# Selective scan: C in SBUF, its product with the states shared by two engines, and two buffers of states

## The chip, the cores and the metric

The kernel runs on one core of one Trainium2 chip. Its time is the device time of one execution in microseconds (us), and the median of the runs counts. Engines are named as in the profile: PE is TensorE's multiplier and PEld its weight load, DVE is VectorE, ACT is ScalarE, POOL is GpSimd, SP is SyncE, which only issues transfers here.

## The reference

The program is a decoder of two blocks on x of shape 4 x 512 x 256. The change touches one layer of the second block, a selective scan with 512 channels and 16 states per channel:

```python
dbc = xc @ W_xp
dtr, Bs, Cs = jnp.split(dbc, [DT_RANK, DT_RANK + N], axis=-1)
dt = jax.nn.softplus(dtr @ W_dt + b_dt)
dA = jnp.exp(dt[..., None] * A)
dBx = (dt * xc)[..., None] * Bs[:, :, None, :]
def step(h, inp):
    h = dA_t * h + dBx_t
    y = jnp.einsum('bdn,bn->bd', h, C_t)
...
y = (y + xc * D_skip) * jax.nn.silu(z)
```

So for each of the 16 states there are four things: a decay dA, an input dBx, a recurrence h along time, and a product of h with C that is summed over the states.

## The kernel before

`scan_channels` holds the 512 channels as 4 chunks (CC) of 128 partitions with time (T = 512) along the free dimension, so one tensor of a state is 128 x 2048. It goes through the 4 sequences (B) in a loop, and inside each through the 16 states (NS), one **turn** per state. Every engine has its own program, and semaphores alone order them. Counters start at START = 1 or FREE = 2 where a buffer is free at first. The buffers of a turn come in pairs, k = turn mod 2, except the states h, of which there is one.

What the engines do in turn t:

- ScalarE (L2420 to L2446): copies B's row, spread over the partitions, from PSUM to SBUF (`Bs`, L2429), makes the decays dA as four exponentials (L2433), and copies the selection matrix of turn t + 2 (`picked`, L2423) once C of turn t has been spread.
- GpSimd (L2371 to L2378): dBx = dtx * Bs (L2377), 128 x 2048, Bs broadcast over the four chunks. It waits for Bs and for the scan of turn t - 2, which frees the buffer.
- VectorE (L2497 to L2510): the scan h = dA * h + dBx over 2048 elements (L2503), then hC = h * C for all four chunks with C read from PSUM (L2509). The scan waits for dA, dBx and the preceding hC.
- TensorE (L2547 to L2590): spreads the rows of B and C over 128 partitions into PSUM (`spread`, L2552) and adds hC into four PSUM banks by a product with the identity (`add_up`, L2556), eight matmul records a turn.

Ahead of the turns of a sequence stand a projection, a convolution (buffers `xp` and `conv`), softplus and the skip term; behind them gating (L2513) and the output projection (L2596). At the end of a sequence the four engines meet (`sequence_end`, L2345). Behind the scan layer comes a wave stage (`waves`) in which VectorE and GpSimd work at the same time on tensors of 128 x 1024 (L2699 to L2704 on GpSimd, L2719 to L2735 on VectorE); the change doesn't touch it.

Of the kernel before, what the change touches and what calls it, by code (L numbers as in the profile page):

```python
# [23 lines left out]
P = 128  # L24
# [2236 lines left out]
def scan_channels(nc, c, xa):  # L2261
# [6 lines left out]
    with Scope(nc, "scan") as s:  # L2268
# [9 lines left out]
        wout = s.sb("wout", [P, CC, D])  # L2278
        b_out = s.sb("bout", [P, D])
        pick = s.sb("pick", [LOW + DBC, NS, 2, P])  # L2280
        xp = s.sb("xp", [P, 2, T])
        conv = s.sb("conv", [P, 2, T])
        xc = s.sb("xc", [P, CC, T])
        zs = s.sb("zs", [P, CC, T])
        whole = s.sb("whole", [LOW + DBC, T], F32R)
# [4 lines left out]
        dtx = s.sb("dtx", [P, CC, T])  # L2290
        picked = s.sb("picked", [LOW + DBC, 2, 2, P], F32R)
        Bs = s.sb("Bs", [P, 2, T])
        dA = s.sb("dA", [P, 2, CC, T])
        dBx = s.sb("dBx", [P, 2, CC, T])
        h = s.sb("h", [P, CC, T])
        hC = s.sb("hC", [P, 2, CC, T])
        e1, e2 = dA[:, 0], dBx[:, 0]
        gated = dBx[:, 1]
        y_ps = [s.ps(f"y{k}", [P, T]) for k in range(CC)]
        B_ps = [s.ps(f"B{k}", [P, T]) for k in range(2)]  # L2300
# [27 lines left out]
        dBx_ready = s.sem("dBx_ready")  # L2328
        scanned = s.sem("scanned")
        hC_ready = s.sem("hC_ready")  # L2330
        summed = s.sem("summed")
        gated_ready = s.sem("gated_ready")
        out_ready = s.sem("out_ready")
# [7 lines left out]
        WORKERS = 4  # L2341
        START = 1
        FREE = 2

        def sequence_end(eng, b):  # L2345
            eng.drain().then_inc(meet, 1)
# [10 lines left out]
        @block.gpsimd  # L2357
        def _(pool):
            pool.wait_ge(loaded, LOADS)
            nc.gpsimd.tensor_tensor(xa[:], xa[:], b_out[:].unsqueeze(1).broadcast_to([P, NT, D]), ALU.add  # L2360
                                    ).then_inc(ready0, 1)
            with pool.Fori(0, B) as b:

                pool.wait_ge(dt_ready, b + 1)
                pool.sem_inc(passed, 1)
                for k in range(2):
                    last = nc.gpsimd.memset(dA[:, k, :, 0:1], 0.0)
                last.then_inc(zero_ready, 1)
                pool.wait_ge(dtx_ready, b + 1)
                pool.sem_inc(passed, 1)  # L2370
                with pool.Fori(0, NS // 2) as i:  # L2371
                    for k in range(2):
                        turn = b * NS + i * 2
                        pool.wait_ge(B_ready, turn + (k + 1 + START))

                        pool.wait_ge(scanned, turn + (k + FREE - 1))
                        nc.gpsimd.tensor_tensor(dBx[:, k], dtx[:], Bs[:, k, :].unsqueeze(1).broadcast_to([P, CC, T]),  # L2377
                                                ALU.mult).then_inc(dBx_ready, 1)  # L2378
                sequence_end(pool, b)

        @block.scalar
        def _(act):
            act.wait_ge(loaded, LOADS)
            nc.scalar.activation(neg_a[:], neg_a[:], ACT.Exp).then_inc(ready0, 1)
            with act.Fori(0, B) as b:
                chain = Chain(act, act_a, per=1)
                chain.start(b)
                for m in range(CC):
                    act.wait_ge(proj_ready, b * (2 * CC) + (m + 1))
                    if m >= 2:  # L2390
                        act.wait_ge(conv_ready, b * CC + (m - 1))
                    nc.scalar.activation(xp[:, m % 2, :], y_ps[m][:], ACT.Identity, bias=b_in[:, m:m + 1]
                                         ).then_inc(xp_ready, 1)
                    if m >= 1:
                        act.wait_ge(conv_ready, b * CC + m)
                        nc.scalar.activation(xc[:, m - 1, :], conv[:, (m - 1) % 2, :], ACT.Silu, bias=conv_b[:, m - 1:m]
                                             ).then_inc(xc_ready, 1)
                act.wait_ge(conv_ready, b * CC + CC)
                nc.scalar.activation(xc[:, CC - 1, :], conv[:, (CC - 1) % 2, :], ACT.Silu, bias=conv_b[:, CC - 1:CC]
                                     ).then_inc(xc_ready, 1)  # L2400
                for m in range(CC):
                    act.wait_ge(proj_ready, b * (2 * CC) + (CC + m + 1))
                    nc.scalar.activation(zs[:, m, :], y_ps[m][:], ACT.Silu, bias=b_in[:, CC + m:CC + m + 1]
                                         ).then_inc(z_ready, 1)
                act.wait_ge(dbc_ready, b + 1)
                nc.scalar.activation(low_rank[:], B_ps[0][0:RANK, :], ACT.Copy).then_inc(rank_ready, 1)
                nc.scalar.activation(whole[:], B_ps[0][0:LOW + DBC, :], ACT.Copy).then_inc(whole_ready, 1)
                for m in range(CC):
                    act.wait_ge(step_ready, b * CC + (m + 1))
                    last = nc.scalar.activation(v[:, m, :], y_ps[m][:], ACT.Identity, bias=b_dt[:, m:m + 1])  # L2410

                last.then_inc(v_ready, 1)
                act.wait_ge(v_ready, b + 1)
                chain.link(nc.scalar.activation(e1, v[:], ACT.Abs))
                nc.scalar.activation(e1, e1, ACT.Exp, scale=-1.0).then_inc(exp_ready, 1)
                act.wait_ge(w_ready, b + 1)
                nc.scalar.activation(dt[:], e2, ACT.Ln).then_inc(log_ready, 1)
                chain.close()

                def pick_rows(k, n, sync):  # L2420
                    if sync is not None:
                        act.wait_ge(C_spread, sync + (1 + START))
                    nc.scalar.activation(picked[:, k], pick[:, ds(n, 1)].rearrange("p a e q -> p (a e) q"), ACT.Copy  # L2423
                                         ).then_inc(pick_ready, 1)

                def spread_and_decay(k, n, turn):
                    act.wait_ge(B_spread, turn + (1 + START))
                    act.wait_ge(dBx_ready, turn + (FREE - 1))
                    nc.scalar.activation(Bs[:, k, :], B_ps[k][:], ACT.Copy).then_inc(B_ready, 1)  # L2429
                    act.wait_ge(scanned, turn + (FREE - 1))  # L2430
                    act.sem_inc(passed, 1)
                    for m in range(CC):
                        last = nc.scalar.activation(dA[:, k, m, 1:], dt[:, m, 1:], ACT.Exp, scale=neg_a[:, m, ds(n, 1)])  # L2433
                    last.then_inc(dA_ready, 1)

                pick_rows(0, 0, None)
                pick_rows(1, 1, None)
                act.wait_ge(dt_ready, b + 1)
                act.sem_inc(passed, 1)
                with act.Fori(0, NS // 2 - 1) as i:  # L2440
                    for k in range(2):
                        turn = b * NS + i * 2 + k
                        spread_and_decay(k, i * 2 + k, turn)
                        pick_rows(k, i * 2 + (k + 2), turn)
                for k in range(2):
                    spread_and_decay(k, NS - 2 + k, b * NS + (NS - 2 + k))  # L2446
                sequence_end(act, b)

        @block.vector
        def _(dve):  # L2450
# [5 lines left out]
            with dve.Fori(0, B) as b:  # L2456
# [40 lines left out]
                with dve.Fori(0, NS // 2) as i:  # L2497
                    for k in range(2):
                        turn = b * NS + i * 2
                        dve.wait_ge(dA_ready, turn + (k + 1))  # L2500
                        dve.wait_ge(dBx_ready, turn + (k + FREE + 1))
                        dve.wait_ge(hC_ready, turn + (k + START))
                        nc.vector.tensor_tensor_scan(flat(h[:]), flat(dA[:, k]), flat(dBx[:, k]), 0.0, ALU.mult, ALU.add  # L2503
                                                     ).then_inc(scanned, 1)
                        dve.wait_ge(scanned, turn + (k + 1 + FREE))
                        dve.wait_ge(C_spread, turn + (k + 1 + START))

                        dve.wait_ge(summed, b * (NS + 1) + i * 2 + (k + START))
                        nc.vector.tensor_tensor(hC[:, k], h[:], C_ps[k][:].unsqueeze(1).broadcast_to([P, CC, T]), ALU.mult  # L2509
                                                ).then_inc(hC_ready, 1)  # L2510
                dve.wait_ge(summed, b * (NS + 1) + (NS + 1 + START))
                for m in range(CC):
# [8 lines left out]

        @block.tensor
        def _(pe):
            pe.sem_inc(dBx_ready, FREE)
            for sem in (B_ready, hC_ready, B_spread, C_spread, summed):
                pe.sem_inc(sem, START)
            pe.wait_ge(loaded, LOADS)
            with pe.Fori(0, B) as b:
# [35 lines left out]
                pe.wait_ge(skip_ready, b + 1)  # L2564
                add_up(1, True)
                pe.wait_ge(B_ready, b * NS + START)
                pe.wait_ge(hC_ready, b * NS + START)
                spread(0, 1, b * NS + 1)
                spread(1, 1, b * NS + 1)
                pe.wait_ge(B_ready, b * NS + (1 + START))  # L2570
# [1 line left out]

                def step(turn, k, last):

                    pe.wait_ge(hC_ready, turn + START)
                    spread(1, 1 - k, turn + 1)
                    if not last:
                        pe.wait_ge(B_ready, turn + (1 + START))
                        spread(0, k, turn + 2)
                    add_up(1 - k, False)  # L2580

                with pe.Fori(0, NS // 2 - 2) as i:
# [3 lines left out]
                step(b * NS + (NS - 2), 0, True)  # L2586
                end = b * NS + (NS - 2)
                for k in range(2):
                    pe.wait_ge(hC_ready, end + (k + 1 + START))
                    add_up(k, False)  # L2590
                pe.wait_ge(gated_ready, b + 1)
                for t in range(TB):
# [691 lines left out]
```

## Time and profile before

| | |
|---|---|
| median of 3 runs | 6544.83 us (6544.52 to 6545.0) |
| the profiled execution | 6534.31 us |
| its span | 6532.5 us |
| busy: PE, DVE, ACT, POOL | 5463.3, 3143.3, 2197.9, 844.1 us |
| mean granted clock of TensorE | 0.894 of full speed |

The busy times are over the whole program of six layers. The selective scan's turns lie between 3840 and 4605 us of the span, in four stretches of about 150 us, one per sequence. Times in the rows below are microseconds from the span's start unless marked ns.

### The profile page before, as it was taken

The numbers are of one execution on the slowest core, as the hardware profiler recorded it, in microseconds if no ns is written. First come the engines' busy times: TensorE is split into PE (matmuls) and PEld (weight loads), VectorE is DVE, ScalarE is ACT, GpSimd is POOL, SyncE is SP. The second block draws the span as 40 slices with busy tenths as digits, with TensorE's granted clock in tenths as the row PEclk, the third lists the DMA queues.
The fourth block names the chain that finished last, engine by engine and source line by source line (L and its number), as shares of the span: only waits on it lengthen the run. The fifth ranks groups of instructions, "written<-read, shape, count | busy, mean of one in ns | idle before, by whom it ended". The sixth has DMA issues, their size and how long they took to land. (4 is left out here: it accounts for less than half of the span.)

```text
span 6532.5 us, 123300 instructions
## 1 busy us (share of the span) xinstructions
PE 5463.3 (84%) x54266; PEld 3187.5 (49%) x54266; DVE 3143.3 (48%) x5666; ACT 2197.9 (34%) x3449; POOL 844.1 (13%) x516
## 2 busy tenths in 40 slices
PE   7766677599999999999899945655369999998899
PEld 3455565456666666666444422222233333335667
DVE  6522322255555555555000167888556666656321
ACT  6522222144444444443111144334124444442110
POOL 0112212211111011000000033343310000000000
PEclk9877877799999999999999978888679999998985
DMA  2301100000000000000100000000000000000100
GB/s 101 121 30 33 33 28 26 30 13 8 23 8 8 23 8 18 8 8 1 72 0 0 0 24 0 0 0 0 4 33 1 11 1 11 1 1 26 66 26 13
DMA packets 34817, 133.87 MB, mean 20 GB/s; under 512 B 6040, under 2 KB 9120, under 8 KB 27568
## 3 DMA queue, kind: packets, MB, share of 16 engines
q1 hardware_dynamic: 34336, 126.62, 5.4%
q8 instruction: 403, 6.60, 0.4%
q14 instruction: 78, 0.64, 0.0%
HBM read 99.35 MB, written 27.26 MB: 19 GB/s over the span
## 5 line engine op out<-in xcount | busy, mean ns | idle before, releaser
L1417 DVE CUSTOM_DVE_ANT_0 ma_prob<-ma_ring,ma_mask 128x400 f32<-128x400 f32 (+1 forms) x1024 | 527.4, 572 | 263.1 <-PE ma_ring L1521 263.1
L1859 DVE TENSOR_REDUCE fa_part<-fa_ring 128x1 f32<-128x512 f32 x768 | 490.1, 686 | 225.2 <-PE fa_ring L1993 153.9
L1815 ACT ACTIVATE fa_prob<-fa_ring 128x512 f32<-128x512 f32 (+1 forms) x832 | 440.5, 600 | 442.2 <-PE fa_ring L1993 359.1
L1973 PE MATMUL fa_ring<-fa_K,fa_Q 32*128 32x512 f32 (+1 forms) x2048 | 534.8, 541 | 2.1
L1430 DVE COPY ma_PT<-ma_ring 128x512 f32<-128x512 f32 x512 | 342.0, 689 | 287.3 <-PE ma_ring L1531 286.9
L1531 PE MATMUL ma_ring<-ident,ma_prob 128*128 128x128 f32 (+1 forms) x3328 | 462.2, 280 | 6.7 <-ACT ma_prob L1376 6.7
L1993 PE MATMUL fa_ring<-fa_Qm,fa_K 32*128 32x512 f32 (+1 forms) x1664 | 467.1, 628 | 0.8 <-DVE fa_Qm L1876 0.8
L1545 PE MATMUL ma_pv<-ma_PT,ma_V 128*64 128x256 f32 (+1 forms) x3328 | 457.8, 393 | 0.0
L2184 PE MATMUL ffn_mid<-ffn_hid,ffn_h 128*128 128x512 f32 x1024 | 441.5, 593 | 9.7 <-DVE ffn_hid L2150 6.3
L1531 PEld LDWEIGHTS ma_ring<-ident,ma_prob 128*128 128x128 f32 (+1 forms) x3328 | 357.1, 141 | 163.6 <-issue 105.1
L2503 DVE TENSOR_TENSOR_SCAN scan_h<-scan_dA,scan_dBx 128x2048 f32<-128x2048 f32 x64 | 407.7, 6370 | 26.4 <-POOL scan_dBx L2377 20.2
L1521 PE MATMUL ma_ring<-ma_K,ma_Q 64*128 64x400 f32 (+1 forms) x2048 | 415.9, 524 | 0.0
L1376 ACT ACTIVATE ma_prob<-ma_prob,ma_neg 128x1601 f32<-128x1601 f32 x256 | 414.6, 1620 | 0.0
L1382 ACT ACTIVATE ma_PT<-ma_ring 128x512 f32<-128x512 f32 (+1 forms) x320 | 189.9, 593 | 482.5 <-PE ma_ring L1531 482.5
L1343 POOL TENSOR_SCALAR ma_diag<-ident,ma_rtotal 128x128 f32<-128x128 f32 x256 | 149.7, 602 | 1536.4 <-DVE ma_rtotal L1435 1536.4
L2556 PE MATMUL scan_y<-scan_hC,ident 128*128 128x512 f32 x544 | 313.4, 730 | 26.2 <-DVE scan_hC L2509 26.2
L1973 PEld LDWEIGHTS fa_ring<-fa_K,fa_Q 32*128 32x128 f32 x2048 | 211.0, 184 | 245.9 <-DVE fa_part L1859 150.5
L1545 PEld LDWEIGHTS ma_pv<-ma_PT,ma_V 128*64 128x64 f32 (+1 forms) x3328 | 198.9, 136 | 264.3 <-issue 178.7
L2377 POOL TENSOR_TENSOR scan_dBx<-scan_dtx,scan_Bs 128x2048 f32<-128x2048 f32 x64 | 290.2, 4537 | 256.1 <-DVE scan_h L2503 246.0
L2184 PEld LDWEIGHTS ffn_mid<-ffn_hid,ffn_h 128*128 128x128 f32 x1024 | 193.9, 190 | 257.3 <-issue 247.8
L886 DVE TENSOR_TENSOR gd_c_X<-gd_c_X,gd_c_lev_w 128x512 f32<-128x512 f32 x48 | 33.0, 688 | 505.4 <-PE gd_c_lev_w L1002 505.4
L1521 PEld LDWEIGHTS ma_ring<-ma_K,ma_Q 64*128 64x128 f32 x2048 | 177.3, 187 | 151.1 <-issue 70.8
(400 smaller groups left out, 8710.2 us busy)
## 6 DMA issues: line engine op xcount, KB each, us to landing
gd_rows<-gp_tile SPq DMA_DIRECT2D x16, 1024.0 KB, 4.2
gd_c_vg<-gd_rows SPq DMA_DIRECT2D x16, 1024.0 KB
moe_own_w<-in_moe_w SPq DMA_DIRECT2D x14, 1024.0 KB
ma_w<-in_ma_w SPq DMA_DIRECT2D x32, 384.0 KB, 3.1
gd_rows<-gp_gate SPq DMA_DIRECT2D x16, 512.0 KB, 5.0
gd_c_qk<-gd_rows SPq DMA_DIRECT2D x16, 512.0 KB
ffn_h<-in_ffn_h SPq DMA_DIRECT2D x2, 4096.0 KB, 27.9
ma_ctxT<-in_ctxT SPq DMA_DIRECT2D x4, 1601.0 KB
```

The source lines that it names most:

```text
L1376: nc.scalar.activation(rows, rows, ACT.Exp, bias=neg[:, t, h:h + 1], scale=SCALE, accum_out=total[:, t, h:h + 1]).then_inc(exp_ready, 1)
L1417: nc.vector.tensor_tensor_reduce(prob[:, u % 2, t, h, k0:k0 + width], bank("S", u, t, n, h)[:, 0:width], mask[:, b % 2, half * 2 + t, k0:k ...
L1430: nc.vector.tensor_copy(PT[0:n, (u * KT + kt) % NPT, :, :], bank("T", u, kt)[0:n, :].rearrange("p (h q) -> p h q", h=2)).then_inc(dve_take ...
L1521: nc.tensor.matmul(bank("S", u, t, n, h)[:, 0:width], Q[rows, q % 2, q0:q0 + P], K[rows, q % 2, k0:k0 + width], start=True, stop=True).the ...
L1531: last = nc.tensor.transpose(bank("T", u, kt)[0:n, h * QH + t * P:h * QH + (t + 1) * P], prob[:, u % 2, t, h, kt * P:kt * P + n], c.ident[:])
L1545: last = nc.tensor.matmul(pv[u % 2][cols, 0:QH], V[0:n, q % 2, kt, cols], PT[0:n, (u * KT + kt) % NPT, h, :], start=(kt == 0), stop=(kt == ...
L1815: nc.scalar.activation(prob[0:n, (u * KT + kt) % PROBS, j, :], bank("scores", u, kt, j)[0:n, :], ACT.Exp, scale=SCALE).then_inc(p_ready, 1)
L1859: ins = nc.vector.tensor_reduce(part[:, t, j, n:n + 1], src[:], AX, ALU.max)
L1973: last = nc.tensor.matmul(bank("chunk", u, i)[:, at * w:(at + 1) * w], Q[rows, b % 2, g, tile * P:(tile + 1) * P], K[rows, b % 2, g, k0:k0 ...
L1993: nc.tensor.matmul(bank("scores", u, kt, j)[0:n, :], K[rows, b % 2, g, kt * P:kt * P + n], Qm[rows, u % 2, :], start=True, stop=True).then ...
L2184: last = nc.tensor.matmul(mid[m % 2][:], w[n][:, k, m * P:(m + 1) * P], hid[e][:, k, :], start=(k == 0), stop=(k == MH - 1))
L2503: nc.vector.tensor_tensor_scan(flat(h[:]), flat(dA[:, k]), flat(dBx[:, k]), 0.0, ALU.mult, ALU.add).then_inc(scanned, 1)
```

## The change

C's spread row is copied from PSUM to SBUF (`Cs`) by ScalarE. The product h * C is split: VectorE does the first two chunks (OURS = 2), GpSimd the other two, each from SBUF. h gets a second buffer, so that the scan of a turn may start while h of the turn before is still read; the scan waits for GpSimd's product of two turns ago. GpSimd's program becomes: dBx of turns 0 and 1, then in each turn the half product of that turn and dBx two turns on. TensorE spreads the next C when ScalarE has copied the last one, and adds up when both halves are there. The convolution's buffers move into the second h.

```diff
-        xp = s.sb("xp", [P, 2, T])
-        conv = s.sb("conv", [P, 2, T])
+        Cs = s.sb("Cs", [P, 2, T])
-        h = s.sb("h", [P, CC, T])
+        h = s.sb("h", [P, 2, CC, T])
+        xp, conv = h[:, 1, 0:2], h[:, 1, 2:4]
+        OURS = CC // 2
...
 (GpSimd)
-                with pool.Fori(0, NS // 2) as i:
+                def inputs(k, turn):
+                    pool.wait_ge(B_ready, turn + (1 + START))
+                    pool.wait_ge(scanned, turn + (FREE - 1))
+                    nc.gpsimd.tensor_tensor(dBx[:, k], dtx[:], Bs[:, k, :].unsqueeze(1).broadcast_to([P, CC, T]),
+                                            ALU.mult).then_inc(dBx_ready, 1)
+                def outputs(k, turn, summed_at):
+                    pool.wait_ge(scanned, turn + (1 + FREE))
+                    pool.wait_ge(C_ready, turn + (1 + START))
+                    pool.wait_ge(summed, summed_at)
+                    nc.gpsimd.tensor_tensor(hC[:, k, OURS:], h[:, k, OURS:], Cs[:, k, :].unsqueeze(1).broadcast_to([P, CC - OURS, T]),
+                                            ALU.mult).then_inc(hC_pool, 1)
+                for k in range(2):
+                    inputs(k, b * NS + k)
+                with pool.Fori(0, NS // 2 - 1) as i:
                     for k in range(2):
...
+                        outputs(k, b * NS + i * 2 + k, b * (NS + 1) + i * 2 + (k + START))
+                        inputs(k, b * NS + i * 2 + (k + 2))
+                for k in range(2):
+                    outputs(k, b * NS + (NS - 2 + k), b * (NS + 1) + (NS - 2 + k + START))
...
 (ScalarE; behind spread_and_decay of a turn, ahead of pick_rows)
+                def take_c(k, turn):
+                    act.wait_ge(C_spread, turn + (1 + START))
+                    act.wait_ge(hC_ready, turn + (FREE - 1))
+                    act.wait_ge(hC_pool, turn + (FREE - 1))
+                    nc.scalar.activation(Cs[:, k, :], C_ps[k][:], ACT.Copy).then_inc(C_ready, 1)
...
 (VectorE)
-                        dve.wait_ge(hC_ready, turn + (k + START))
-                        nc.vector.tensor_tensor_scan(flat(h[:]), flat(dA[:, k]), flat(dBx[:, k]), 0.0, ALU.mult, ALU.add
+                        dve.wait_ge(hC_ready, turn + (k + FREE))
+                        dve.wait_ge(hC_pool, turn + (k + FREE - 1))
+                        nc.vector.tensor_tensor_scan(flat(h[:, k]), flat(dA[:, k]), flat(dBx[:, k]), 0.0, ALU.mult, ALU.add
                                                      ).then_inc(scanned, 1)
-                        dve.wait_ge(C_spread, turn + (k + 1 + START))
+                        dve.wait_ge(C_ready, turn + (k + 1 + START))
-                        nc.vector.tensor_tensor(hC[:, k], h[:], C_ps[k][:].unsqueeze(1).broadcast_to([P, CC, T]), ALU.mult
+                        nc.vector.tensor_tensor(hC[:, k, 0:OURS], h[:, k, 0:OURS], Cs[:, k, :].unsqueeze(1).broadcast_to([P, OURS, T]), ALU.mult
                                                 ).then_inc(hC_ready, 1)
...
 (TensorE, step)
-                    pe.wait_ge(hC_ready, turn + START)
+                    pe.wait_ge(C_ready, turn + START)
                     spread(1, 1 - k, turn + 1)
                     if not last:
                         pe.wait_ge(B_ready, turn + (1 + START))
                         spread(0, k, turn + 2)
+                    pe.wait_ge(hC_ready, turn + FREE)
+                    pe.wait_ge(hC_pool, turn + FREE)
                     add_up(1 - k, False)
```

## Rows read from the trace of the kernel before

**Rows 1.** Busy time of each engine in the first sequence's turns, with TensorE's granted clock:

```profile
core 0: us, PE busy (x) PEld busy (x) DVE busy (x) ACT busy (x) POOL busy (x), PEclk, DMA share, GB/s
3845.60:3988.91 143.31, 78.12 (x147) 34.13 (x147) 138.51 (x32) 57.04 (x90) 68.00 (x15) 0.81 0.00 0
```

**Rows 2.** Instructions of single lines: count, ns min/median/max, first and last start:

```profile
L2503 DVE TENSOR_TENSOR_SCAN scan_h<-scan_dA,scan_dBx x64: 4425/6342/8719, 3845.6 to 4595.6; 128x2048 f32<-128x2048 f32 x64
...
L2509 DVE TENSOR_TENSOR scan_hC<-scan_h,scan_C x64: 2286/2287/2290, 3854.6 to 4600.2; 128x2048 f32<-128x2048 f32 x64
...
L2493 DVE TENSOR_TENSOR scan_dtx<-scan_dt,scan_xc x4: 2291/2292/2293, 3838.2 to 4451.8; 128x2048 f32<-128x2048 f32 x4
```

**Rows 3.** Timeline, first turns: start, us, engine, line, operation [idle before <-releaser]:

```profile
3841.06 8.98 POOL L2377 TENSOR_TENSOR scan_dBx<-scan_dtx,scan_Bs 128x2048 f32<-128x2048 f32 x2 [2.55 <-DVE scan_dtx L2493]
...
3845.61 8.70 DVE L2503 TENSOR_TENSOR_SCAN scan_h<-scan_dA,scan_dBx 128x2048 f32<-128x2048 f32 x1 [5.08 <-POOL scan_dBx L2377]
...
3854.40 4.54 POOL L2377 TENSOR_TENSOR scan_dBx<-scan_dtx,scan_Bs 128x2048 f32<-128x2048 f32 x1 [4.36 <-DVE scan_h L2503]
...
3854.60 2.29 DVE L2509 TENSOR_TENSOR scan_hC<-scan_h,scan_C 128x2048 f32<-128x2048 f32 x1 [0.29 <-DVE scan_h L2503]
3856.99 6.22 DVE L2503 TENSOR_TENSOR_SCAN scan_h<-scan_dA,scan_dBx 128x2048 f32<-128x2048 f32 x1
...
3858.12 5.55 PE L2556 MATMUL scan_y<-scan_hC,ident 128*128 128x512 f32 x8
...
3863.34 2.29 DVE L2509 TENSOR_TENSOR scan_hC<-scan_h,scan_C 128x2048 f32<-128x2048 f32 x1
3863.36 4.54 POOL L2377 TENSOR_TENSOR scan_dBx<-scan_dtx,scan_Bs 128x2048 f32<-128x2048 f32 x1 [4.43 <-DVE scan_h L2503]
...
3865.73 6.46 DVE L2503 TENSOR_TENSOR_SCAN scan_h<-scan_dA,scan_dBx 128x2048 f32<-128x2048 f32 x1
...
3865.78 0.47 PE L2552 MATMUL scan_C<-scan_parts,scan_picked 112*128 112x512 f32 x1 [2.10 <-DVE scan_hC L2509]
...
3866.32 3.60 PE L2556 MATMUL scan_y<-scan_hC,ident 128*128 128x512 f32 x8
...
3872.27 4.53 POOL L2377 TENSOR_TENSOR scan_dBx<-scan_dtx,scan_Bs 128x2048 f32<-128x2048 f32 x1 [4.36 <-DVE scan_h L2503]
```

**Rows 4.** Timeline of VectorE, the end of the first sequence's turns:

```profile
3979.68 2.29 DVE L2509 TENSOR_TENSOR scan_hC<-scan_h,scan_C 128x2048 f32<-128x2048 f32 x1 [0.28 <-DVE scan_h L2503]
3982.07 4.42 DVE L2503 TENSOR_TENSOR_SCAN scan_h<-scan_dA,scan_dBx 128x2048 f32<-128x2048 f32 x1
3986.62 2.29 DVE L2509 TENSOR_TENSOR scan_hC<-scan_h,scan_C 128x2048 f32<-128x2048 f32 x1
```

**Rows 5.** Waits in the turns: who waited for whom, us, times, longest:

```profile
POOL scan_dBx L2377 <- DVE scan_h L2503: 246.0, 56, 4.4
```

**Rows 6.** Timeline of the wave stage, VectorE and GpSimd, two sequences:

```profile
4663.78 2.53 POOL L2703 TENSOR_TENSOR wave_kdv<-wave_f,wave_d 128x1024 f32<-128x1024 f32 x1 [0.21 <-POOL wave_f L2700]
4664.15 3.24 DVE L2721 SCALAR_TENSOR_TENSOR wave_angle<-wave_turns,wave_up 128x1024 f32<-128x1024 f32 x1
...
4666.39 2.76 POOL L2704 TENSOR_TENSOR wave_d<-wave_up 128x1024 f32<-128x1024 f32 x1
4667.43 2.80 DVE L2723 SCALAR_TENSOR_TENSOR wave_angle<-wave_turns,wave_angle 128x1024 f32<-128x1024 f32 x1
...
4670.87 1.22 DVE L2727 TENSOR_TENSOR wave_s<-wave_up 128x1024 f32<-128x1024 f32 x1
...
4696.17 1.94 DVE L2721 SCALAR_TENSOR_TENSOR wave_angle<-wave_turns,wave_up 128x1024 f32<-128x1024 f32 x1
4697.25 3.06 POOL L2703 TENSOR_TENSOR wave_kdv<-wave_f,wave_d 128x1024 f32<-128x1024 f32 x1 [0.21 <-POOL wave_f L2700]
```

**Rows 7.** Line group of GpSimd at 128 x 1024: count, busy us, mean ns, idle before:

```profile
L793 POOL TENSOR_TENSOR gd_c_og<-gd_c_og,gd_c_rstd 128x1024 f32<-128x1024 f32 x16 | 36.8, 2300 | 2.4 <-DVE gd_c_rstd L925 2.4
```

**Rows 8.** Line groups of ScalarE in the scan stage:

```profile
L2429 ACT ACTIVATE scan_Bs<-scan_B 128x512 f32<-128x512 f32 x64 | 38.0, 593 | 5.7 <-PE scan_B L2552 5.3
...
L2423 ACT ACTIVATE scan_picked<-scan_pick 112x256 fp32r x56 | 23.3, 415 | 33.0 <-PE scan_C L2552 33.0
```

More of the change, by code:

```diff
@@ L2330, in scan_channels @@
         hC_ready = s.sem("hC_ready")
+        hC_pool = s.sem("hC_pool")
+        C_ready = s.sem("C_ready")
         summed = s.sem("summed")
@@ L2370, in _ @@
                 pool.sem_inc(passed, 1)
-                with pool.Fori(0, NS // 2) as i:
-                    for k in range(2):
[L2373 to L2378, printed above, removed]
+                def inputs(k, turn):
[12 more added lines that the diff above has]
+                with pool.Fori(0, NS // 2 - 1) as i:
+                    for k in range(2):
+                        outputs(k, b * NS + i * 2 + k, b * (NS + 1) + i * 2 + (k + START))
+                        inputs(k, b * NS + i * 2 + (k + 2))
+                for k in range(2):
+                    outputs(k, b * NS + (NS - 2 + k), b * (NS + 1) + (NS - 2 + k + START))
                 sequence_end(pool, b)
@@ L2418, in _, with pick_rows @@
                 chain.close()
-                def pick_rows(k, n, sync):
-                    if sync is not None:
-                        act.wait_ge(C_spread, sync + (1 + START))
+                def take_c(k, turn):
[3 more added lines that the diff above has]
+                    nc.scalar.activation(Cs[:, k, :], C_ps[k][:], ACT.Copy).then_inc(C_ready, 1)
+                def pick_rows(k, n):
                     nc.scalar.activation(picked[:, k], pick[:, ds(n, 1)].rearrange("p a e q -> p (a e) q"), ACT.Copy
@@ L2434, in spread_and_decay @@
                     last.then_inc(dA_ready, 1)
-                pick_rows(0, 0, None)
-                pick_rows(1, 1, None)
+                pick_rows(0, 0)
+                pick_rows(1, 1)
                 act.wait_ge(dt_ready, b + 1)
@@ L2443, in _ @@
                         spread_and_decay(k, i * 2 + k, turn)
-                        pick_rows(k, i * 2 + (k + 2), turn)
+                        take_c(k, turn)
+                        pick_rows(k, i * 2 + (k + 2))
                 for k in range(2):
                     spread_and_decay(k, NS - 2 + k, b * NS + (NS - 2 + k))
+                    take_c(k, b * NS + (NS - 2 + k))
                 sequence_end(act, b)
@@ L2523, in _ @@
         def _(pe):
-            pe.sem_inc(dBx_ready, FREE)
-            for sem in (B_ready, hC_ready, B_spread, C_spread, summed):
+            for sem in (dBx_ready, hC_ready, hC_pool):
+                pe.sem_inc(sem, FREE)
+            for sem in (B_ready, C_ready, B_spread, C_spread, summed):
                 pe.sem_inc(sem, START)
@@ L2566, in _ @@
                 pe.wait_ge(B_ready, b * NS + START)
-                pe.wait_ge(hC_ready, b * NS + START)
+                pe.wait_ge(C_ready, b * NS + START)
                 spread(0, 1, b * NS + 1)
@@ L2588, in _ @@
                 for k in range(2):
-                    pe.wait_ge(hC_ready, end + (k + 1 + START))
+                    pe.wait_ge(hC_ready, end + (k + 1 + FREE))
+                    pe.wait_ge(hC_pool, end + (k + 1 + FREE))
                     add_up(k, False)
```

## The prediction

> **What bounds the kernel now.** I began at the page. The selective scan lies around slices 23 to 28, where no engine is at nine tenths, so the bound there is not one busy engine. [Rows 1] give that stretch: in 143.31 us of the first sequence VectorE is busy 138.51, GpSimd 68.00, ScalarE 57.04, TensorE 78.12. VectorE looks like the bound, and a busy time alone would say: take work off it.
>
> [Rows 2] warn against that. The 64 scans L2503 have one shape and one amount of work, yet take 4425 ns at least, 6342 in the median and 8719 at most; the product with C (L2509) always takes 2286 to 2290. Something stretches the scan and leaves the product alone. The timeline [rows 3] shows what. The scan that starts at 3845.61 runs 8.70 us to 3854.31; GpSimd's pair of products ends at 41.06 + 8.98 = 3850.04, and the scan ends 4.27 us later. The next starts at 3856.99, GpSimd ends at 3858.94, the scan at 3863.21: 4.27 later again. The one after: 3867.90 and 3872.19, 4.29. The last scan of a sequence [rows 4] has no GpSimd beside it and takes 4.42. So a scan makes no progress while a GpSimd product of two SBUF tensors runs; it takes its own 4.27 us after that has ended. The product with C reads h from SBUF and C from PSUM, and lies beside GpSimd at its full speed.
>
> Hence a turn is GpSimd's product plus the scan: 0.12 us from the scan's end to GpSimd's start + 4.54 + 4.27 = 8.93. From 3854.40 to 3872.27 [rows 3] two turns take 17.87, half of which is 8.93. The product with C (2.29) lies wholly inside GpSimd's 4.54: **it costs the turn nothing now.** The waits [rows 5] fit: GpSimd's product has waited 246.0 us, in 56 waits of at most 4.4, and each time for the scan.
>
> Is the exclusion special to the scan, or to GpSimd being first? [Rows 6], the wave stage behind the scan, say no to both. VectorE's two-input operation L2721 (128x1024, SBUF) starts at 4664.15, GpSimd ends at 4666.31, and L2721 ends at 4667.39, 1.08 later; alone such an operation takes 1.22 (L2727). GpSimd's next (4666.39) ends at 4669.15, 1.76 after L2721; VectorE's L2723 ends at 4670.23, 1.08 after that. They go strictly in turn, and the one that waits goes next. In the second sequence GpSimd's L2703 starts while VectorE runs: VectorE ends at 4698.11, L2703 at 4700.31, 2.20 later. So GpSimd is held by VectorE as well.
>
> **The change, part by part.** Name for turn t: I(t) GpSimd's product dBx, S(t) the scan, V(t) VectorE's half of the product with C, G(t) GpSimd's half. GpSimd's order becomes G(t), I(t+2); VectorE's stays S(t), V(t).
>
> Removed: VectorE's 2.29 us per turn, which was covered by I. Gain: nothing.
>
> Added, V: 128x1024. Moving C to SBUF does not make it faster per element: an SBUF pair of 2048 takes 2292 (L2493) against 2287 with C in PSUM [rows 2]. But it is now a two-SBUF-input operation and loses its cover: 1.08 us in turn [rows 6], 1.22 at an idle GpSimd.
>
> Added, G: no row has it. It has I's form (a full tensor times one broadcast over the chunks) at half size: 4.54/2 = 2.27. L793 at 128x1024 takes 2.30 [rows 7]; L2703, released by VectorE, 2.20; the subtraction of two slices of one tensor, L2704, 1.76 [rows 6]. I take 2.20, the row with two different inputs, multiplied, at this size and in this situation; the ends are 1.76 and 2.30. All of it is new time in the exclusive sequence. I itself, when released, I put at 4.54 less the same 0.07: 4.47.
>
> Sum. All four now exclude one another, and nothing is left to lie beside them. Two orders are possible, by who starts first at the scan's end. Now GpSimd starts 0.09 us after it in one parity of turn and 0.15 in the other, VectorE 0.29 and 0.13 [rows 3]: a tie in the second. If VectorE leads once, the order is V, G, S, I, somebody always stands waiting, and so it stays: 1.08 + 2.20 + 4.27 + 4.47 = 12.02 a turn. If GpSimd always leads: 0.15 + 2.27 + 1.08 + 4.47 + 4.27 = 12.24.
>
> A sequence from the end of its first scan to the end of its last product now takes 3988.91 - 3854.31 = 134.6 us [rows 3, 4]. VectorE leading: the first turn has no I in it, 0.13 + 1.22 + 2.20 + 4.27 = 7.8; 14 turns of 12.02 are 168.3; the last pair 0.13 + 1.22 + 2.20 = 3.6: 179.7, or 45.1 more. GpSimd leading: 14 x 12.24 = 171.4; then 2.42 + 1.08 + 4.27 and 2.42 + 1.08: 182.7, or 48.1 more. Four sequences: **+180** or **+192** us.
>
> The profiled execution is 6534.3 us (span 6532.5), 10.5 under the median of the runs, 6544.8. On its own time the sum is 6714 (or 6726); on the median, 6725 (or 6737).
>
> A handover may have a price that these rows hold only in part. From row to row VectorE's 1.08 and 4.27 are below their lone times (1.22, 4.42), so a handover costs it nothing; GpSimd's 2.20 is also below 2.27. I charge nothing. The Trainium skill, "SBUF — State Buffer", section "A bandwidth-pool intuition that's wrong (but worth ruling out)", has the loser blocked until VectorE's end and about 115 ns more. By that, an estimate, two handovers to GpSimd a turn would add 0.23 us, some 15 us in 64 turns, and the time would be 6740.
>
> Edits that I cost at nothing, with their cover. ScalarE's copy of C: 64 of about 593 ns as the copies of B [rows 8]; ScalarE has 57 busy of 143 us [rows 1], 64 x 0.59 = 38 us if that cover were gone. It waits for both halves of turn t-2; queued behind it are the next pick of rows, the copy of B and the decays, all needed a turn later. GpSimd's new waits (scan, copied C, summed): behind them stands I(t+2), which waits for the same scan anyway. VectorE's new wait for G(t-2) before S(t): GpSimd does G(t-2) before I(t), and S(t) needs I(t) in any case. TensorE waits for two halves before adding up; its adding takes 5.55 or 3.60 us [rows 3] and is due two turns on, so there are over 12 us for it. The copied C frees its PSUM bank sooner, so the next spread is earlier. The convolution's buffers move into the second h, written only after the convolution of the same sequence: no wait. No DMA is moved; SP's queue is untouched.
>
> **The rivals.**
> 1. *V is not excluded* and lies beside GpSimd as the product does now. Then a turn is 0.15 + 2.27 + 4.47 + 4.27 = 11.2, or 2.2 more; 14 x 2.2 less 0.5 at the end (0.15 + 2.2 + 4.27 + 0.15 + 2.27 = 9.0 for 134.6 - 14 x 8.93 = 9.6) is some 30.5, four times that 122: 6667. Against it: L2721 and L2723, also two SBUF inputs on VectorE, were held [rows 6].
> 2. *Faster: two engines that run truly side by side* once GpSimd comes second or the pieces are short. It decides at the scan's end: if G proceeds while S(t+1) runs, GpSimd alone sets the turn, 0.15 + 2.27 + 4.47 = 6.9, or 2.0 less: 14 x 2.0 x 4 = 112 less, 6433. For it: VectorE's own work is only 4.42 + 1.22. Against it: 60 scans lost every microsecond that GpSimd ran beside them [rows 2], and L2703 was held when it came second [rows 6].
> 3. *The copy of C comes late*, and pick, spread and copy stand in the turn: 0.42 (L2423) + 0.47 + 0.59 [rows 3, 8], 1.5 x 64 = 95 more: 6820. Against it: the bank's two turns of slack.
> 4. *The change does nothing*, because G falls where both engines idle. The turn of 8.93 has only 0.12 idle [rows 3]; G is 2.2.
>
> **How the numbers follow.** The exclusive sum has 0.87 (VectorE leading 0.5, GpSimd leading 0.37), rival 1 0.05, rival 2 0.03, rival 3 0.04, rival 4 0.01. I forecast 6725. G at its low end, 1.76, gives 28 less, 6697; a tenth of a microsecond at each of four handovers gives 26 more, 6751, and 6760 with GpSimd leading and less than that. The range 6690 to 6760 leaves out rivals 1 to 4, 0.13 in all. Faster than by 0.2% (13 us, about what a measurement of this kernel can tell from no change) is rival 2, 0.03; within it rival 4 and partial overlaps, 0.02; slower 0.95.
>
> **What the profile after would show.** Right: turns of 12.0 to 12.2 us; scans whose span holds a wait (about 2.2 + 4.27 if VectorE leads, 4.47 + 4.27 if GpSimd does); V far above 1.22 for what it waits; VectorE's busy time grown though its work fell. The end of each operation should stand 1.08 (V), 4.27 (S), 2.2 (G), 4.47 (I) after the end of the other engine's. Wrong: V at 1.22 throughout (rival 1), scans of 4.42 beside a GpSimd product (rival 2), or idle time of both engines that ends at ScalarE's copy (rival 3).

## The result and the profile after

The changed kernel took 6713.32 us in the median (6708.05 to 6721.95), the kernel before 6544.68 beside it (four runs, one more than in the table above): a ratio of 1.0263, 95% interval 1.0246 to 1.0281. It is slower. The profiled executions differ by 6708.05 - 6534.31 = 173.7 us.

The busy times of the first sequence, from the end of its first scan to the end of its last product, before and then after (columns as in [rows 1]):

```profile
3854.31:3988.91 134.60, 78.12 (x147) 34.13 (x147) 129.82 (x32) 54.26 (x86) 63.56 (x14) 0.83 0.00 0
```

```profile
3857.51:4035.29 177.78, 95.13 (x145) 39.43 (x145) 172.10 (x31) 61.12 (x100) 173.05 (x30) 0.74 0.00 0
```

That stretch took 134.6 us and takes 177.8 now; the other three sequences agree with the first within 0.05 us in either kernel. The difference, 43.2 us, times four sequences is 172.8: the whole loss lies in the turns. TensorE's clock is lower in them (0.74 for 0.83), but no wait of VectorE or GpSimd in the stretch ends at TensorE, before or after, so this isn't the cause. Both engines now look full, VectorE with 172.10 and GpSimd with 173.05 of 177.78 us, though VectorE was given half a product less. The instructions of single lines, which answer to [rows 2], show why a busy time deceives here (ns min/median/max):

```profile
L2527 DVE TENSOR_TENSOR_SCAN scan_h<-scan_dA,scan_dBx x64: 6386/6422/8561, 3848.9 to 4767.8; 128x2048 f32<-128x2048 f32 x64
...
L2533 DVE TENSOR_TENSOR scan_hC<-scan_h,scan_Cs x64: 1224/5212/5291, 3857.7 to 4774.3; 128x1024 f32<-128x1024 f32 x64
...
L2385 POOL TENSOR_TENSOR scan_hC<-scan_h,scan_Cs x64: 3314/3318/3389, 3857.8 to 4774.3; 128x1024 f32<-128x1024 f32 x64
...
L2378 POOL TENSOR_TENSOR scan_dBx<-scan_dtx,scan_Bs x64: 4499/8638/8648, 3844.2 to 4758.0; 128x2048 f32<-128x2048 f32 x64
```

Every one of the four is recorded far above its work. No scan is down at 4.42 any more; its least is 6.386. In the median, VectorE's half product, 1.22 us of work, is recorded with 5.2, and GpSimd's dBx, 4.50 at least, with 8.6. The recorded span of a held instruction holds its wait. The timeline of the first turns [rows 3] shows who waits for whom:

```profile
3857.70 1.23 DVE L2533 TENSOR_TENSOR scan_hC<-scan_h,scan_Cs 128x1024 f32<-128x1024 f32 x1 [0.20 <-DVE scan_h L2527]
...
3857.80 3.33 POOL L2385 TENSOR_TENSOR scan_hC<-scan_h,scan_Cs 128x1024 f32<-128x1024 f32 x1 [4.58 <-DVE scan_h L2527]
...
3859.02 6.40 DVE L2527 TENSOR_TENSOR_SCAN scan_h<-scan_dA,scan_dBx 128x2048 f32<-128x2048 f32 x1
3861.10 8.64 POOL L2378 TENSOR_TENSOR scan_dBx<-scan_dtx,scan_Bs 128x2048 f32<-128x2048 f32 x1
...
3865.54 5.28 DVE L2533 TENSOR_TENSOR scan_hC<-scan_h,scan_Cs 128x1024 f32<-128x1024 f32 x1
...
3869.70 3.32 POOL L2385 TENSOR_TENSOR scan_hC<-scan_h,scan_Cs 128x1024 f32<-128x1024 f32 x1
...
3870.86 6.45 DVE L2527 TENSOR_TENSOR_SCAN scan_h<-scan_dA,scan_dBx 128x2048 f32<-128x2048 f32 x1
3872.98 8.64 POOL L2378 TENSOR_TENSOR scan_dBx<-scan_dtx,scan_Bs 128x2048 f32<-128x2048 f32 x1
...
3877.49 5.21 DVE L2533 TENSOR_TENSOR scan_hC<-scan_h,scan_Cs 128x1024 f32<-128x1024 f32 x1 [0.19 <-DVE scan_h L2527]
```

Read the ends. VectorE leads the first time (V starts at 3857.70, G at 3857.80). From then on each end stands a fixed time behind the other engine's: I ends at 3869.74; V at 3870.82, 1.08 later; G at 3873.02, 2.20 later; S at 3877.31, 4.29 later; and I at 3881.62, 4.31 later. The four make 11.88 us, the turn. The stretch ends as it began, with V and G released by the same scan and V 0.04 us ahead:

```profile
4031.86 1.23 DVE L2533 TENSOR_TENSOR scan_hC<-scan_h,scan_Cs 128x1024 f32<-128x1024 f32 x1
```

```profile
4031.90 3.39 POOL L2385 TENSOR_TENSOR scan_hC<-scan_h,scan_Cs 128x1024 f32<-128x1024 f32 x1 [4.44 <-DVE scan_h L2527]
```

ScalarE's copy of C is 64 x 595 ns and waits for GpSimd's half, never the other way (waits in the turns: us, times, longest):

```profile
ACT scan_Cs L2441 <- POOL scan_hC L2385: 262.6, 56, 5.0
```

### The profile page after: what moved, and what is told of

Its sections match the earlier page's. It is cut to its first block and busy times, and to the rows that moved or that the text cites. A ratio compares the mean times of both kernels' runs of the same rounds, so it can differ in the third digit from the quotient of the medians.

```text
span 6706.1 us, 123750 instructions
## 1 busy us (share of the span) xinstructions
PE 5530.8 (82%) x54266; PEld 3209.1 (48%) x54266; DVE 3309.6 (49%) x5666; ACT 2230.2 (33%) x3513; POOL 1286.8 (19%) x580
## 5 line engine op out<-in xcount | busy, mean ns | idle before, releaser
L2581 PE MATMUL scan_y<-scan_hC,ident 128*128 128x512 f32 x544 | 394.0, 891 | 354.9 <-POOL scan_hC L2385 354.9
L2378 POOL TENSOR_TENSOR scan_dBx<-scan_dtx,scan_Bs 128x2048 f32<-128x2048 f32 x64 | 519.7, 8123 | 9.4 <-DVE scan_dtx L2516 9.4
L2581 PEld LDWEIGHTS scan_y<-scan_hC,ident 128*128 128x128 f32 x544 | 153.7, 296 | 570.3 <-issue 569.6
L2533 DVE TENSOR_TENSOR scan_hC<-scan_h,scan_Cs 128x1024 f32<-128x1024 f32 x64 | 303.5, 4742 | 10.1 <-DVE scan_h L2527 6.2
```

The source lines that it names most:

```text
L2581: last = nc.tensor.matmul(y_ps[m][:], c.ident[:], hC[:, k, m, :], start=first, stop=True, skip_group_check=True)
```

## The experiments

The theory under test: a VectorE operation with two SBUF inputs and a GpSimd product exclude one another, one instruction at a time; a VectorE operation with one input in PSUM is free of this. The main rival: VectorE is held, or not, whatever its operands are, and the loss comes of something else in the change (the added copy, the second h, the order). The first four ran together beside one set of runs of the kernel before (median 6541.23), the last three beside another (6547.44).

**One operand back to PSUM.** The changed kernel, with VectorE's half reading C from PSUM:

```diff
-  nc.vector.tensor_tensor(hC[:, k, 0:OURS], h[:, k, 0:OURS], Cs[:, k, :]...
+  nc.vector.tensor_tensor(hC[:, k, 0:OURS], h[:, k, 0:OURS], C_ps[k][:]...
 (TensorE, step)
   pe.wait_ge(C_ready, turn + START)
+  pe.wait_ge(hC_ready, turn + FREE)
   spread(1, 1 - k, turn + 1)
```

> The changed kernel with VectorE's half of the product reading C from PSUM again (GpSimd's half reads the copy in SBUF; TensorE also waits for VectorE's half before the next C is spread). Theory, exclusion of VectorE operations with two SBUF inputs: V drops out of the exclusive sequence and always takes about 1.22 us; a turn is scan 4.29 + G 2.20 + I 4.31 to 4.54 = 10.8 to 11.1 us in place of 11.88, so 48 to 65 us less than the changed kernel: 6648 to 6665 us. Rival, GpSimd holds any VectorE operation whatever its operands: V keeps its span of 5.2 us and the time stays at 6713 us.

Measured: 6652.49 us, ratio to the kernel before 1.0170 (1.0153 to 1.0186), so 61 us under the changed kernel. Timeline of VectorE:

```profile
3864.13 6.39 DVE L2527 TENSOR_TENSOR_SCAN scan_h<-scan_dA,scan_dBx 128x2048 f32<-128x2048 f32 x1 [3.18 <-POOL scan_dBx L2378]
3870.71 1.22 DVE L2533 TENSOR_TENSOR scan_hC<-scan_h,scan_C 128x1024 f32<-128x1024 f32 x1 [0.19 <-DVE scan_h L2527]
3874.88 6.54 DVE L2527 TENSOR_TENSOR_SCAN scan_h<-scan_dA,scan_dBx 128x2048 f32<-128x2048 f32 x1 [2.95 <-POOL scan_dBx L2378]
3881.55 1.22 DVE L2533 TENSOR_TENSOR scan_hC<-scan_h,scan_C 128x1024 f32<-128x1024 f32 x1
...
3892.53 1.22 DVE L2533 TENSOR_TENSOR scan_hC<-scan_h,scan_C 128x1024 f32<-128x1024 f32 x1 [0.19 <-DVE scan_h L2527]
```

and of GpSimd in the same stretch:

```profile
3866.19 8.66 POOL L2378 TENSOR_TENSOR scan_dBx<-scan_dtx,scan_Bs 128x2048 f32<-128x2048 f32 x1
```

GpSimd's dBx (3866.19 to 3874.85) is held until the scan's end at 3870.52 and ends 4.33 later. V starts at 3870.71, inside the running dBx, and takes 1.22: it isn't held, nor are the others (1.220 to 1.222 in all 64), and it doesn't hold dBx. Two turns take 3892.53 - 3870.71 = 21.82, so one is 10.91; the place of one operand, with the one wait that it adds on TensorE, is worth 0.97 us a turn. The rival, held whatever the operands, falls, and the time lies in the expected range.

**Two buffers of h alone.** The kernel before, and of the change only this:

```diff
-  h = s.sb("h", [P, CC, T])
+  h = s.sb("h", [P, 2, CC, T])
+  xp, conv = h[:, 1, 0:2], h[:, 1, 2:4]
```

> The kernel before with two buffers of h and the convolution's buffers inside the second, and nothing else of the change. Theory: the scan stands behind the product on the same engine in any case, so the turn stays 8.93 us and the time 6545 us, within 7 us. Rival, the single h held the scan back: turns below 8.93 us, over 13 us faster.

Measured: 6544.89 us, ratio 1.0003 (0.9993 to 1.0013): no difference. Starts of VectorE's product two turns apart stay 17.87 us apart:

```profile
3867.96 2.29 DVE L2508 TENSOR_TENSOR scan_hC<-scan_h,scan_C 128x2048 f32<-128x2048 f32 x1 [0.28 <-DVE scan_h L2502]
...
3885.83 2.29 DVE L2508 TENSOR_TENSOR scan_hC<-scan_h,scan_C 128x2048 f32<-128x2048 f32 x1 [0.28 <-DVE scan_h L2502]
```

The second h neither costs nor brings anything by itself.

**C in SBUF, no split.** The changed kernel without GpSimd's half:

```diff
-  OURS = CC // 2
+  OURS = CC
 (GpSimd: outputs and all waits on hC_pool left out)
```

> The changed kernel without the split: two buffers of h, C copied to SBUF by ScalarE, VectorE does all four chunks of the product from SBUF, GpSimd only dBx as before. Theory: the product (2.29 alone, about 2.16 when it is released) loses its cover beside GpSimd, so a turn is 4.31 + 2.16 + 4.29 to 4.54 + 2.16 + 4.29 + 0.1, 10.8 to 11.1 us, and a sequence some 25 to 29 us longer than before: 6645 to 6660 us. Rival, only GpSimd's added product costs and the place of C costs nothing: 6545 us.

Measured: 6661.37 us, ratio 1.0174 (1.0157 to 1.0191), just over the upper end of what was expected. VectorE's timeline:

```profile
3868.40 2.29 DVE L2520 TENSOR_TENSOR scan_hC<-scan_h,scan_Cs 128x2048 f32<-128x2048 f32 x1
3870.73 8.63 DVE L2514 TENSOR_TENSOR_SCAN scan_h<-scan_dA,scan_dBx 128x2048 f32<-128x2048 f32 x1
3879.55 6.54 DVE L2520 TENSOR_TENSOR scan_hC<-scan_h,scan_Cs 128x2048 f32<-128x2048 f32 x1 [0.19 <-DVE scan_h L2514]
3886.20 4.43 DVE L2514 TENSOR_TENSOR_SCAN scan_h<-scan_dA,scan_dBx 128x2048 f32<-128x2048 f32 x1
3890.75 2.29 DVE L2520 TENSOR_TENSOR scan_hC<-scan_h,scan_Cs 128x2048 f32<-128x2048 f32 x1
```

and GpSimd's:

```profile
3868.42 6.65 POOL L2377 TENSOR_TENSOR scan_dBx<-scan_dtx,scan_Bs 128x2048 f32<-128x2048 f32 x1 [6.82 <-DVE scan_h L2514]
3879.43 4.51 POOL L2377 TENSOR_TENSOR scan_dBx<-scan_dtx,scan_Bs 128x2048 f32<-128x2048 f32 x1 [4.36 <-DVE scan_h L2514]
```

Here nobody always stands waiting, so the race at the scan's end is run anew each turn: VectorE leads in one parity (it starts at 3868.40, GpSimd at 3868.42; 2.29, then the scan is held to 8.63), GpSimd in the other (it starts at 3879.43, VectorE at 3879.55; 6.54, then an unheld scan of 4.43). Two turns take 22.35, one 11.17, or 2.24 more than 8.93. That is nearly the product's whole 2.29, which lay under GpSimd before. The theory's lower end, 10.76, counted every operation as released; 0.41 more is mostly the price of the unheld starts: an operation that nobody held takes its full lone time, with a gap ahead of it. So moving C to SBUF, with ScalarE's copy and no work added to GpSimd, already costs some seven tenths of the change's loss (120 of 169 us).

**Order forced.** The changed kernel, with V made to wait for G of the same turn:

```diff
   dve.wait_ge(C_ready, turn + (k + 1 + START))
+  dve.wait_ge(hC_pool, turn + (k + 1 + FREE))
```

> The changed kernel, with VectorE's half made to wait for GpSimd's half of the same turn. Theory, the sum of the exclusive pieces counts and the order only through the gaps: the order becomes G, I, V, scan, with a wake-up ahead of G: 0.2 + 2.27 + 4.4 + 1.08 + 4.29 = 12.2 to 12.4 us a turn, 20 to 30 us more than the changed kernel: 6733 to 6743 us. Rival, the loss comes of VectorE going first and holding GpSimd up: the time falls below 6700 us.

Measured: 6766.79 us, ratio 1.0345 (1.0327 to 1.0362). Timeline of VectorE, then of GpSimd:

```profile
3867.89 5.32 DVE L2534 TENSOR_TENSOR scan_hC<-scan_h,scan_Cs 128x1024 f32<-128x1024 f32 x1 [2.75 <-POOL scan_hC L2385]
3873.24 4.42 DVE L2527 TENSOR_TENSOR_SCAN scan_h<-scan_dA,scan_dBx 128x2048 f32<-128x2048 f32 x1
...
3885.95 4.42 DVE L2527 TENSOR_TENSOR_SCAN scan_h<-scan_dA,scan_dBx 128x2048 f32<-128x2048 f32 x1
3893.13 5.31 DVE L2534 TENSOR_TENSOR scan_hC<-scan_h,scan_Cs 128x1024 f32<-128x1024 f32 x1 [2.76 <-POOL scan_hC L2385]
```

```profile
3867.61 4.51 POOL L2378 TENSOR_TENSOR scan_dBx<-scan_dtx,scan_Bs 128x2048 f32<-128x2048 f32 x1
3877.96 2.36 POOL L2385 TENSOR_TENSOR scan_hC<-scan_h,scan_Cs 128x1024 f32<-128x1024 f32 x1 [5.84 <-DVE scan_h L2527]
3880.29 4.49 POOL L2378 TENSOR_TENSOR scan_dBx<-scan_dtx,scan_Bs 128x2048 f32<-128x2048 f32 x1
3890.53 2.38 POOL L2385 TENSOR_TENSOR scan_hC<-scan_h,scan_Cs 128x1024 f32<-128x1024 f32 x1 [5.76 <-DVE scan_h L2527]
```

The direction is the theory's and the rival falls, but the size was too small: a turn is (3893.13 - 3867.89) / 2 = 12.62 where at most 12.4 was expected. Most of the 0.38 above the lower sum of 12.24 lies in operations that weren't released by another's end: the scan takes 4.42, not the 4.29 of a released one; GpSimd's half takes 2.36 and 2.38, not 2.27; dBx ends 4.46 after the half, not 4.4. GpSimd's starts, 0.30 after the scan in one turn (3877.66) and 0.16 in the next (3890.37), are near the 0.2 assumed. 64 turns of 0.74 make 47 of the 53 us; the rest wasn't followed.

**Less of GpSimd, more under it.** If GpSimd's span and the scan bound the kernel before, and PSUM operands are free, then the way down is to shorten GpSimd's product and to give VectorE the rest with B read from PSUM. The kernel before, with one chunk of dBx on VectorE behind its product with C:

```diff
+  SHARE = 3
 (GpSimd)
-  nc.gpsimd.tensor_tensor(dBx[:, k], dtx[:], Bs[:, k, :]...
+  nc.gpsimd.tensor_tensor(dBx[:, k, 0:SHARE], dtx[:, 0:SHARE], Bs[:, k, :]...
 (VectorE, two turns ahead, behind the product with C)
+  dve.wait_ge(B_ready, turn + (1 + START))
+  dve.wait_ge(scanned, turn + (FREE - 1))
+  nc.vector.tensor_tensor(dBx[:, k, SHARE:], dtx[:, SHARE:], B_ps[k][:]..., ALU.mult).then_inc(x_ready, 1)
 (TensorE, ahead of the next spread of B into this bank)
+  pe.wait_ge(x_ready, turn + (1 + FREE))
```

> The kernel before, with one of the four chunks of dBx taken from GpSimd and given to VectorE, which reads B from PSUM for it, behind its product with C. Theory, GpSimd's span and the scan exclude one another and VectorE operations with a PSUM operand lie beside GpSimd: a turn is 0.12 + 3/4 of 4.54 + 4.27 = 7.8 us in place of 8.93, if VectorE's 2.29 + 0.68 and three gaps (3.3 us) fit beside the 3.4; 14 turns and 2.2 us at the start make 18 us a sequence, so 65 to 75 us less than before: 6466 to 6480 us. Rival, VectorE's added chunk is held by GpSimd and stands in the turn: 8.3 to 8.5 us a turn, 6500 to 6510 us.

Then the same with that chunk's B read from the copy in SBUF, `Bs[:, k, :]` for `B_ps[k][:]`; the wait for `x_ready` moves with it from TensorE's next spread of B to ScalarE's next copy of B:

> The same, but VectorE reads B for its chunk from the copy in SBUF: one operand's place differs. Theory: the chunk now waits for GpSimd's three and then takes 0.55 us in the exclusive sequence, and the scan starts behind it: 0.12 + 3.4 + 0.55 + 4.42 = 8.5 us a turn, about 6510 us, 30 to 40 us above the run with B in PSUM. Rival, the operand's place does not matter: equal to that run within 7 us.

And with B in PSUM and `SHARE = 2`, two chunks on each engine:

> Two of the four chunks on VectorE with B in PSUM. Theory: VectorE becomes the bound, 0.2 + 2.29 + 0.1 + 1.25 + 0.1 + 4.42 = 8.35 us a turn, some 50 us less than before: about 6490 us, slower than with one chunk. Rival, GpSimd's span still sets the turn: 0.12 + 2.27 + 4.27 = 6.7 us, about 6400 us.

Measured: one chunk from PSUM 6474.22 us, ratio 0.9895 (0.9878 to 0.9912); one chunk from SBUF 6509.55, 0.9949 (0.9931 to 0.9966); two chunks from PSUM 6471.38, 0.9886 (0.9866 to 0.9906). The first two times are as expected; the third was expected at 6490, above the first, and its rival at 6400, and both missed. The timeline with one chunk from PSUM, VectorE and then GpSimd:

```profile
3857.45 2.29 DVE L2515 TENSOR_TENSOR scan_hC<-scan_h,scan_C 128x2048 f32<-128x2048 f32 x1 [0.29 <-DVE scan_h L2510]
3859.65 0.68 DVE L2502 TENSOR_TENSOR scan_dBx<-scan_dtx,scan_B 128x512 f32<-128x512 f32 x1
3860.25 4.73 DVE L2510 TENSOR_TENSOR_SCAN scan_h<-scan_dA,scan_dBx 128x2048 f32<-128x2048 f32 x1
...
3873.17 2.29 DVE L2515 TENSOR_TENSOR scan_hC<-scan_h,scan_C 128x2048 f32<-128x2048 f32 x1 [0.28 <-DVE scan_h L2510]
```

```profile
3857.24 3.46 POOL L2379 TENSOR_TENSOR scan_dBx<-scan_dtx,scan_Bs 128x1536 f32<-128x1536 f32 x1 [4.36 <-DVE scan_h L2510]
```

with one chunk from SBUF:

```profile
3852.67 2.29 DVE L2516 TENSOR_TENSOR scan_hC<-scan_h,scan_C 128x2048 f32<-128x2048 f32 x1 [0.29 <-DVE scan_h L2511]
3854.88 1.58 DVE L2503 TENSOR_TENSOR scan_dBx<-scan_dtx,scan_Bs 128x512 f32<-128x512 f32 x1
3856.38 4.41 DVE L2511 TENSOR_TENSOR_SCAN scan_h<-scan_dA,scan_dBx 128x2048 f32<-128x2048 f32 x1
...
3869.57 2.29 DVE L2516 TENSOR_TENSOR scan_hC<-scan_h,scan_C 128x2048 f32<-128x2048 f32 x1 [0.28 <-DVE scan_h L2511]
```

```profile
3852.46 3.44 POOL L2379 TENSOR_TENSOR scan_dBx<-scan_dtx,scan_Bs 128x1536 f32<-128x1536 f32 x1 [4.36 <-DVE scan_h L2511]
```

with two chunks from PSUM, VectorE alone:

```profile
3855.30 2.29 DVE L2515 TENSOR_TENSOR scan_hC<-scan_h,scan_C 128x2048 f32<-128x2048 f32 x1 [0.29 <-DVE scan_h L2510]
3857.50 1.21 DVE L2502 TENSOR_TENSOR scan_dBx<-scan_dtx,scan_B 128x1024 f32<-128x1024 f32 x1
3858.63 4.42 DVE L2510 TENSOR_TENSOR_SCAN scan_h<-scan_dA,scan_dBx 128x2048 f32<-128x2048 f32 x1
...
3871.21 2.29 DVE L2515 TENSOR_TENSOR scan_hC<-scan_h,scan_C 128x2048 f32<-128x2048 f32 x1 [0.28 <-DVE scan_h L2510]
```

The same 128x512 product takes 0.68 us inside GpSimd's span (to 3860.70) with B in PSUM; with B in SBUF it takes 1.58 and ends 0.56 after GpSimd (3855.90). The turn is 7.86 against 8.45: the operand's place again, in a second operation, worth 35 us in all. With two chunks the scan is at 4.42, held by nobody: VectorE is the bound, as the theory had it, but at 7.95 us a turn and not 8.35. I had put 0.1 us between VectorE's instructions; in fact the next starts 0.08 to 0.09 before the recorded end of the one before. By the turn two chunks are slower than one, as forecast; in time they aren't: the first scan of the sequence, 5.55 us there and 7.63 with one chunk, makes up for it. Both PSUM versions beat both kernels, and the 3 us between them is inside the spread of their runs.

## Why the prediction was right

**The bound.** That a turn is GpSimd's product plus the scan, and that VectorE's 2.29 us lay under it for nothing, held: giving VectorE, the busier engine, one or two chunks of GpSimd's product made the kernel 1.1% faster, while taking half a product off VectorE was part of a change that made it 2.6% slower.

**The order.** VectorE was forecast to lead, with 0.5 against 0.37 for GpSimd, and to keep the lead because somebody always waits. It led in the first turn by 0.10 us, and the same order runs through all four sequences. Who would start first was weighed and not worked out, so that part was near a toss-up; little hung on it, since the sum with GpSimd leading, 6737, lies in the range too. No run shows that second order (G, V, I, scan): the forced one was G, I, V, scan.

**The terms.** V was put at 1.08 and measured 1.08; G 2.20 and 2.20; the scan 4.27 and 4.29. I was mis-sized: 4.47 taken, 4.31 measured when a scan releases it. I took from its lone 4.54 only the 0.07 by which 2.27 differs from 2.20; the lone time is 4.50 at least in this trace, so a released dBx saves 0.19 or more of it. 0.16 us in 14 turns of 4 sequences is 9 us; the sequence came to 177.8 where 179.7 stood. The forecast 6725 was 12 us over the median 6713, inside the range of 6690 to 6760. Against the profiled execution, 6714 stood for 6708.05; the other half of the 12 is the 10.5 us that the forecast added to get from profile to median, where the changed kernel's profile lay 5.3 under its median.

**The handover.** The Trainium skill, "SBUF — State Buffer", section "A bandwidth-pool intuition that's wrong (but worth ruling out)", gives about 115 ns after VectorE's end, measured there on a DMA whose descriptors GpSimd writes; carried over to GpSimd's products, as an estimate, it made 6740. The trace doesn't agree for these products: a released dBx ends 4.31 us after the scan and a released half 2.20 after V, less than the 4.50 and 2.36 that they take unheld.

**The rivals.** V not excluded, priced at 6667 as a rival, is what the first experiment made by putting C back into PSUM: 6652. So the rival's price was near, and the condition under which it holds, an operand in PSUM, was missing from it. Engines side by side: no scan beside GpSimd got through in 4.42. Copy of C late: ScalarE's copy waited 262.6 us for GpSimd's half, and no wait in the trace ends at that copy. A change that does nothing: not seen.

**What the parts cost.** The second h nothing; C in SBUF without the split, with the copy on ScalarE, 120 us (6661.37 - 6541.23); the split with C in SBUF on both engines another 52 (6713.32 - 6661.37), to within the 3.5 us between the two medians of the kernel before. By the turn that last step is 11.88 - 11.17 = 0.71 us: GpSimd's half adds 2.20, halving VectorE's product takes off about 1.1, and the 0.41 of unheld starts goes.

## What to carry to other kernels

Before giving GpSimd part of VectorE's work, look whether the spans of VectorE's operations on SBUF grow beside it: if their ends stand a fixed time behind GpSimd's ends, the two engines form one queue, and work moved between them in SBUF stays in that queue at the other engine's price. Half the product with C took 2.20 us of it on GpSimd and 1.08 on VectorE, so moving it to GpSimd lost, while one chunk of dBx moved to VectorE gained 0.5% even from SBUF. An operand in PSUM took VectorE's products out of that queue (a scan with one wasn't tried), so copying it to SBUF can lose a cover worth the whole operation, and leaving it there lets VectorE work under GpSimd. Read such a stage by the ends of the instructions and by turns, not by busy time, since a held instruction counts as busy.

## What was not expected of the hardware

Which engine leads can be decided once and kept, or decided anew each turn: in the changed kernel the order of the first race held for every sequence, and with C in SBUF and no split VectorE led in every second turn only.

Two SBUF inputs are not the whole condition for being held. In the wave stage of the kernel before, VectorE's L2725 has one input, in SBUF. Alone it takes 0.69 us; beside GpSimd it takes 2.27 and ends at 4703.70, 0.55 after GpSimd's end at 4703.15:

```profile
4670.26 0.69 DVE L2725 TENSOR_SCALAR wave_angle<-wave_angle 128x1024 f32<-128x1024 f32 x1
...
4701.43 2.27 DVE L2725 TENSOR_SCALAR wave_angle<-wave_angle 128x1024 f32<-128x1024 f32 x1
```

```profile
4700.39 2.76 POOL L2704 TENSOR_TENSOR wave_d<-wave_up 128x1024 f32<-128x1024 f32 x1
```

The experiments show that a product with one operand in PSUM is free; they don't show which operations on SBUF alone would be.

TensorE's granted clock over the same part of a sequence fell from 0.83 of full speed to 0.74, both means between its two levels, 2.4 and 1.2 GHz; TensorE was busy 78.12 of 134.60 us there and is busy 95.13 of 177.78.
